# Attention between two low-rank adapters: six exponential slots in place of four, a later load of the output weights, and the last unit's row sums split

### What does this kernel compute?

```python
x = x + 0.5 * ffn(layernorm(x), A, B, Wr, br)      # 8 routed adapters of rank 16
x = x + attn(layernorm(x), Wq, Wo, kv_cache, block_table)
x = x + 0.5 * ffn(layernorm(x), A, B, Wr, br)
# attn: x is (2, 4096, 4096), 32 query heads of 128, 8 key heads, 8192 keys
q = rope((hidden @ Wq).reshape(B, S, 32, 128).transpose(0, 2, 1, 3))
scores = einsum('bhsd,bhtd->bhst', q, K) / sqrt(128)
ctx = einsum('bhst,bhtd->bhsd', softmax(scores), V)
out = ctx @ Wo
```

### Which lines change?

The first 1,860 of the 2,048 steps use six slots: the four of PT and two in the part of QC that will hold the queries of the last two heads; from then on there are four again, and the first rope that writes there waits until TensorE has used the slots. ScalarE's wait for VectorE's add goes six steps back in place of four. The load of the first three tiles of output weights is issued after the last query has been roped, where before it was issued when the last query product was done. In the last unit the sums of the odd steps above 16 go to TensorE as well (7 more steps), and VectorE's fold of its sums comes after its last add.

```diff
+def on_pe(U, n):
+    return n >= NDVE or (U == NU - 1 and n > NST // 2 and n % 2 == 1)
+
+FIRST_PE = [min(n for n in range(NST) if on_pe(U, n)) for U in range(NU)]
+LAST_DVE = [max(n for n in range(NST) if not on_pe(U, n)) for U in range(NU)]
...
-    ADDS.append((ADDS[-1] if ADDS else 0) + (1 if 0 < _n < NDVE else 0))
+    ADDS.append((ADDS[-1] if ADDS else 0) + (0 if _n == 0 or on_pe(2 * _h + _t, _n) else 1))
...
+S6 = 12 * (next(s for s, q in QEND.items() if q == NU - 4) // 12)
...
         def pslot(s):
-            return PT[:, (s % 4) * 1024:(s % 4 + 1) * 1024]
+            k = s % 6 if s < S6 else s % 4
+            return PT[:, k * 1024:(k + 1) * 1024] if k < 4 else QC[:, (26 + k) * 1024:(27 + k) * 1024]
+
+        def before(s):
+            return s - 6 if s < S6 + 4 else s - 4
...
-            if n == NDVE:
+            if n == FIRST_PE[U]:
                 t.wait_ge(aQe, min(U + 4, NU))
                 if U > 0:
                     t.wait_ge(aLn, U)
...
-            if n >= NDVE:
+            if on_pe(U, n):
                 for k in range(2):
                     mm = t.matmul(PQ, ONES[:, :], half(pslot(s), k),
-                                  start=(n == NDVE and k == 0), stop=(n == NST - 1 and k == 1))
+                                  start=(n == FIRST_PE[U] and k == 0), stop=(n == NST - 1 and k == 1))
...
                 sc.wait_ge(tS, s + 1)
-                if s >= 4:
-                    _, h, tt, n = STEPS[s - 4]
+                if before(s) >= 0:
+                    _, h, tt, n = STEPS[before(s)]
                     if n == 0:
                         sc.wait_ge(vAcc, ADDS[IDX[2 * h + tt, 1]])
-                    elif n < NDVE:
-                        sc.wait_ge(vAcc, ADDS[s - 4])
+                    elif not on_pe(2 * h + tt, n):
+                        sc.wait_ge(vAcc, ADDS[before(s)])
...
+            if q == NU - 4:
+                v.wait_ge(tC, S6 + 1)
             v.tensor_tensor(qc(q // 2, q % 2), T1, T2, ALU.add).then_inc(vRope, 1)
...
-                if 0 < n < NDVE:
+                if n > 0 and not on_pe(U, n):
                     v.wait_ge(aP, s + 1)
...
-                if n == NDVE - 1:
+                if n == LAST_DVE[U]:
                     v.wait_ge(vAcc, ADDS[s])
                     v.tensor_tensor(RL[:, :], half(acc(tt), 0), half(acc(tt), 1),
                                     ALU.add).then_inc(vFold, 1)
...
+            g.wait_ge(vRope, NU)
             for i in range(3):
                 gp_wo(g, i)
-            g.wait_ge(vRope, NU)
             g.dma_start(ATW, at_d).then_inc(dAT, 16)
```

More of the change, by code:

```diff
@@ L42 @@
 IDX = {(2 * h + tt, n): s for s, (_, h, tt, n) in enumerate(STEPS)}
+def on_pe(U, n):
+    return n >= NDVE or (U == NU - 1 and n > NST // 2 and n % 2 == 1)
+FIRST_PE = [min(n for n in range(NST) if on_pe(U, n)) for U in range(NU)]
+LAST_DVE = [max(n for n in range(NST) if not on_pe(U, n)) for U in range(NU)]
 ADDS = []
-for _s, (_, _, _, _n) in enumerate(STEPS):
-    ADDS.append((ADDS[-1] if ADDS else 0) + (1 if 0 < _n < NDVE else 0))
+for _s, (_, _h, _t, _n) in enumerate(STEPS):
+    ADDS.append((ADDS[-1] if ADDS else 0) + (0 if _n == 0 or on_pe(2 * _h + _t, _n) else 1))
 Q0, Q1 = 4, 27
@@ L678, in dv_attention @@
                     else:
-                        v.wait_ge(vAcc, ADDS[IDX[U, n - 1]])
+                        v.wait_ge(vAcc, ADDS[s] - 1 if on_pe(U, n - 1) else ADDS[IDX[U, n - 1]])
                         v.tensor_tensor(acc(tt), acc(tt), pslot(s), ALU.add).then_inc(vAcc, 1)
-                if n == NDVE - 1:
+                if n == LAST_DVE[U]:
                     v.wait_ge(vAcc, ADDS[s])
```

### What does the profiler show before the change?

One profiled execution on the slowest core, in us unless ns is written; L12 is line 12 of the kernel. 1 busy time (PEld: TensorE's weight loads), 2 busy tenths in 40 slices (PEclk: granted clock), 3 DMA queues, 4 the chain that ended last, 5 costly groups with the idle time before them and its releaser, 6 DMA issues.

```text
span 3177.1 us, 44301 instructions; the slowest of 8 cores (3169.3 to 3177.1 us)
## 1 busy us (share of the span) xinstructions
PE 3042.1 (96%) x13502; PEld 1286.3 (40%) x13502; DVE 2490.3 (78%) x2287; ACT 2292.0 (72%) x2382; POOL 121.7 (4%) x234
## 2 busy tenths in 40 slices
PE   7899999999999999999999999999999999999995
PEld 2334444444444444444444444444444334444441
DVE  3689999999999999999999999999999970000005
ACT  4478888888888888888888888888888861111110
POOL 0100000001000100000000000000000000000000
PEclk9899999999999999999999999999999999999998
DMA  8510032004100400140023002200310536533327
GB/s 240 111 32 18 17 54 34 18 17 64 25 18 18 70 18 17 28 66 18 17 39 57 17 18 46 41 18 17 57 31 11 116 93 150 120 67 68 68 51 271
DMA packets 61178, 179.15 MB, mean 56 GB/s; under 512 B 7956, under 2 KB 16276, under 8 KB 56340
## 3 DMA queue, kind: packets, MB, share of 16 engines
q0 software_dynamic: 33120, 104.99, 20.6%
q1 hardware_dynamic: 27828, 71.32, 6.8%
HBM read 251.11 MB, written 21.76 MB: 86 GB/s over the span
## 4 chain that ended last, share of the span: by engine, by line
PE 85%; ACT 6%; DVE 4%; issue 3%; DMA 2%; ACTq 0%; DVEq 0%; SPq 0%; POOL 0%; POOLq 0%
PE PC L397 16%; PE PB L380 14%; PE PA L380 13%; PE PX L367 12%; PE PX L397 8%; PE PB L436 7%; PE PA L436 7%; ACT PT L547 4%; PE PX L406 2%; PE PX L409 2%; DVE ACC L680 2%; PE PX L269 1%; PE PC L267 1%; PE PX L275 1%; ACT RL L525 1%
## 5 line engine op out<-in xcount | busy, mean ns | idle before, releaser
L680 DVE TENSOR_TENSOR ACC<-ACC,PT 128x1024 f32<-128x1024 f32 x1792 | 2069.7, 1217 | 80.9 <-ACT PT L547 65.2
L547 ACT ACTIVATE PT<-PA 128x1024 bf16<-128x1024 f32 x1024 | 1050.5, 1026 | 159.6 <-DVE ACC L680 38.1
L547 ACT ACTIVATE PT<-PB 128x1024 bf16<-128x1024 f32 x1024 | 1049.6, 1025 | 133.1 <-DVE ACC L680 50.3
L397 PE MATMUL PC<-PT,VT 128*128 128x512 bf16 x2752 | 819.4, 379 | 0.6 <-ACT PT L547 0.6
L367 PE MATMUL PX<-XB,WQ 128*128 128x512 bf16 x1984 | 670.0, 380 | 15.7 <-ACT RL L521 15.7
L380 PE MATMUL PA<-QC,KT 128*128 128x512 bf16 x2048 | 609.8, 379 | 26.4 <-ACT PT L547 22.4
L380 PE MATMUL PB<-QC,KT 128*128 128x512 bf16 x2048 | 609.7, 379 | 24.3 <-ACT PT L547 20.7
L397 PEld LDWEIGHTS PC<-PT,VT 128*128 128x128 bf16 x2752 | 268.2, 98 | 327.9 <-issue 3.7
L397 PE MATMUL PX<-PT,VT 128*128 128x512 bf16 x1344 | 400.4, 379 | 0.0
L380 PEld LDWEIGHTS PB<-QC,KT 128*128 128x128 bf16 x2048 | 182.3, 97 | 320.6 <-issue 167.5
L380 PEld LDWEIGHTS PA<-QC,KT 128*128 128x128 bf16 x2048 | 186.2, 97 | 302.6 <-issue 138.3
(11 more groups left out here) (179 smaller groups left out, 1219.7 us busy)
## 6 DMA issues: line engine op xcount, KB each, us to landing
WQ<-wq POOLq DMA_DIRECT2D x64, 512.0 KB, 5.3
XB<-wo POOLq DMA_DIRECT2D x32, 1024.0 KB, 8.5
KT<-kt POOLq DMA_DIRECT2D x64, 256.0 KB, 4.3
VT<-vt POOLq DMA_DIRECT2D x64, 256.0 KB, 4.4
QC<-x SPq DMA_DIRECT2D x20, 512.0 KB, 18.5
XB<-x SPq DMA_DIRECT2D x19, 512.0 KB, 13.1
QQ<-QQ SPq DMA_DIRECT2D x128, 64.0 KB, 2.4
y<-XB SPq DMA_DIRECT2D x10, 512.0 KB, 10.0
```

Of the source, the lines that this page charges most:

```text
L397: mm = t.matmul(CB[U % 3], vtile(2 * n + k), half(pslot(s), k), start=(n == 0 and k == 0), stop=(n == NST - 1 and k == 1))
L547: sc.activation(pslot(s), SC[s % 2][:, :], AF.Exp, bias=-SHIFT, scale=ISQ).then_inc(aP, 1)
L680: v.tensor_tensor(acc(tt), acc(tt), pslot(s), ALU.add).then_inc(vAcc, 1)
```

### What were the times without the change?

| | |
|---|---|
| time, median of 3 (lowest, highest) | 3183.42 us (3179.6, 3316.1) |
| the profiled execution's own time, its span | 3178.65 us, 3177.1 us |
| PE, DVE, ACT busy, share of the span | 96%, 78%, 72% |
| chain that ended last: PE, ACT, DVE | 85%, 6%, 4% |
| mean granted TensorE clock, cores | 0.989 to 0.992 |
| exponentials (line 547), both buffers | 2048 at 1.03 us, 2,100 us in all |
| adds of exponentials (line 680) | 1792 at 1.22 us, 2,070 us in all |

### Did it help?

Run time went down by 0.87%.

The kernel after takes 3154.02 us (3153.43 to 3154.31) against 3183.42 us, a ratio of 0.9913 with a 95% interval of 0.9899 to 0.9927: 28 us faster, well inside 2%. Executions in which the cores of one die ran at a visibly lower clock are left out of the times after the change, the ratios and all comparisons, so that the ratio is 3153.74 us against 3181.51 us, the medians of what is left, and not against 3183.42 us.

A forecast was written before the change was run, and what follows sets the result against it. The prediction took TensorE to set attention's pace, with VectorE close behind. Gains of 35 us from the slots, 6 us from the later load and 4 us from the shared sums made 45 us, from 3183 to 3138 us, likely 3110 to 3174.

The forecast's parts named there:

- The failed step: Attention's 58 units with six slots: less of ScalarE's wait for VectorE's adds saves 0.6 us a unit, 35 us.
- VectorE's busy time as a bound: Attention units: VectorE, busy 480 us in 500, allows a unit to shrink by 1.5 us at most.
- The later load of output weights: Around the last rope: the rotation no longer lands late behind the output weights, which saves about 6 us.
- The split sums of the last unit: Last steps: shared sums end the 1.75 us wait for the last fold and VectorE finishes sooner, 4 us.
- The way to slower: Attention units: VectorE lags two more adds, TensorE waits 1 us a unit for folds, 3205 us; slower by over 2%: 3%.

### Why the forecast gain was too large

Forecast were 3138 us, 45 us less than the kernel before; measured were 3154.02 us, a ratio of 0.9913 or 28 us less. The direction held and the time lies in the range of 3110 to 3174 us, but the size did not hold, and one term of the sum is the main cause.

- **The main cause of the gain: two more slots for exponentials.** Alone they took the kernel to 0.993 of its time. In the kernel after they gave 21.8 us of the 25.3 us by which the cores' mean span fell: 17.2 us in 61 of the 64 units (37.93 to 37.65 us in the mean) and 4.6 us ahead of them, at the start of attention. A unit in the steady middle gained 0.36 us.
- **The failed step: 0.6 us a unit, 35 us in all.** The prediction took about half of ScalarE's wait for VectorE's adds, 1.3 us a unit, to be on TensorE's path. It measured 0.28 us a unit in the mean, 17.2 us in all, and 0.36 us in a steady one. The wait did go (72.6 to 27.1 us over 2160 us), but ScalarE's wait for TensorE's scores grew from 56.6 to 165.9 us: in most steps with a query product beside the scores TensorE sets the pace, and ScalarE waits for one or the other. The prediction also looked for the pauses only where no query product runs. Of the 0.36 us, 0.15 lie there; the other 0.21 lie beside query products, in the two steps behind a rope and a scaling that keep VectorE from its adds for 2.5 us.
- **What holds TensorE still.** With half of the exponentials left out in just the 8 of 32 steps without a query product a unit shrank by 0.74 us more. With 2 of VectorE's 29 adds of a unit left out a steady unit stayed the same, 37.61 against 37.62 us. So at least half of the 1.4 us of pauses a unit that are left (an estimate: what 2208 matmuls at 0.43 us a pair, and some 6 us more for the float32 ones among them, leave of 500 us) is ScalarE's work in those steps.

The rows of the kernel after show ScalarE in steps without a query product: from the second row of it on each record follows the one before without a pause, an eviction (line 550) lies between the exponentials, and TensorE's score pairs come 1.05 us apart where its work in a step is 0.86 us (1.41 us at the end, with 0.43 us of sums in it):

```profile
2478.73 1.02 ACT L564 ACTIVATE PT<-PB 128x1024 bf16<-128x1024 f32 x1 [0.19 <-PE PB L397]
2478.84 0.59 PE L397 MATMUL PA<-QC,KT 128*128 128x512 bf16 x2
...
2479.78 1.02 ACT L564 ACTIVATE PT<-PA 128x1024 bf16<-128x1024 f32 x1
2479.90 0.59 PE L397 MATMUL PB<-QC,KT 128*128 128x512 bf16 x2
...
2480.71 0.59 ACT L550 ACTIVATE QQ<-PX 128x512 bf16<-128x512 f32 x1
2480.95 0.59 PE L397 MATMUL PA<-QC,KT 128*128 128x512 bf16 x2
2481.18 1.03 ACT L564 ACTIVATE PT<-PB 128x1024 bf16<-128x1024 f32 x1
...
2482.09 1.05 ACT L564 ACTIVATE PT<-PA 128x1024 bf16<-128x1024 f32 x1
2482.36 0.59 PE L397 MATMUL PB<-QC,KT 128*128 128x512 bf16 x2
```

More slots lie behind ScalarE. Ahead of it are two score buffers, and the kernel lets TensorE run only two steps in front; whether a third would help was not tried. The Trainium skill, "ScalarE: Activation LUTs", section "What ACT_TABLE_LOAD costs", gives 186 ns and 0.833 ns an element for an activation with immediate operands, and an overlap of 93 ns for the next: 1.04 us and, as an estimate, 0.95 us from start to start here. The rows come within 5% of it, with 1.02 us and 0.91 us (2481.18 to 2482.09).

- **VectorE's busy time as a bound.** The prediction let a unit shrink by at most 1.5 us, as VectorE was busy for 480 us of 500. This did not bind: with half of these exponentials left out VectorE reached 492.92 us of 500 and a unit was 1.0 us shorter than before the change.
- **Not foreseen: the start of attention.** VectorE waits 9 us for the second rotation, which held TensorE for 4.52 us and halved its clock; with six slots the wait is 1.20 us and the clock stays. That gave 4.6 us, of which the next two units, 2.2 us longer than before, took back about half. VectorE has its late adds still to do there: with 2 adds of each unit left out those two units were 2.1 us shorter.
- **The later load of output weights: 6 us forecast.** Alone it gave 2.2 us ahead of the output product, with a ratio of 0.9989 (0.9978 to 1.0), which reaches no change. The wait of 4.90 us became 1.31 us and the halved clock went, as forecast, but in these steps VectorE owes 24 adds at 1.14 us and sets the pace. Before, VectorE was busy for 20.00 of the 20 us from 2520 us on, at the start of which TensorE's clock was low, so only the time that VectorE stood still, 3.50 us in the row of the slowest core, could be won.
- **The split sums of the last unit: 4 us forecast.** They were not run alone. By difference they gave 3.3 us: the last two units gained 5.5 us, of which 2.2 are the later load's. Against the kernel with the slots alone, where this part took 104.3 us and not 98.3, it is 3.8 us. The wait of 1.75 us for the fold is gone. This term held, as far as a difference shows it.
- **The way to slower, TensorE waiting for a late fold of VectorE's sums, 1 us a unit and 3205 us.** It exists, but only once: 0.83 us at the first fold, where VectorE is still behind from the late rotation, and 2.99 us with eight slots. In the steady units of the kernel after it does not appear. The price was also added up a little high: 64 units at 1 us on top of 3138 us are 3202 us.
- **At the edges, 2.0 us were lost:** 1.0 us ahead of attention, where the change touches nothing, and 1.0 us in the output part. Both are no larger than the standard deviation between cores (1.1 to 1.5 us), so they may be noise. Of the second, 0.6 us is a longer wait for the load into PT (0.8 to 1.4 us in the mean of the cores). With the loads of x put behind it that wait went, and the output part took 570.5 us where it had taken 570.6 before the change.

### What carries over to other kernels?

A wait of an engine that is not the slowest may be long and still worth little: before it is priced, ask step by step which engine sets the pace, and count only what reaches that one. Here 45.5 us less wait of ScalarE gave 17.2 us. Look also behind each piece of work that takes the adding engine away for a while, as the rope does here. Matmuls started per stretch tell a gain that TensorE's busy time hides. More buffers cover a single late event (4.6 us here for one, 2.2 of them given back behind it), but in the steady part a fourth pair bought nothing that the third had not, and let too far ahead the next wait is a direct one. A stall and a low clock are worth removing only as far as no other engine has a backlog of its own under them.

### What did the runs show of the hardware?

VectorE's adds of 128x1024 float32 are recorded at 1.22 us each, but their spacing depends on what they add to. When two units' adds alternate between two accumulators, 24 of them take 27.32 us, 1.14 us each (2493.88 us in the kernel after). In the last steps of the kernel before, where each add waits for the one before it on the same accumulator, ten take 13.18 us, 1.32 us each:

```profile
2591.00 13.18 DVE L680 TENSOR_TENSOR ACC<-ACC,PT 128x1024 f32<-128x1024 f32 x10
```

So a chain costs 16% more than two interleaved ones, 0.18 us an add. That the wait for the last one's result is the cause was not tested alone; it is what the two stretches differ in. The Trainium skill, "VectorE: DVE Perf Modes", section "The DRAIN you can't avoid", says of a run of copies that a semaphore after each costs nothing. The rows here do not test that, as every add has a semaphore in both stretches.

TensorE's granted clock had a third value beside its two levels. On cores 0 to 3 of one chip it was 0.81 for about 5 us, seven times some 300 us apart, in two kernels, and a unit with such a fall was about 1 us longer; cores 4 to 7 of that chip had none. The same value stands once on two cores of the kernel after (4.5 us from 2243 us), where the unit took 38.51 us in place of the 37.71 of the other cores.
